# Target logits of the first graph layer made beside the sort, from unsorted edges

## The chip, the cores and the metric

One core of one Trainium2 chip runs the whole kernel. A core has TensorE (PE, matrix products and transposes, its weight loads shown apart as PEld), VectorE (DVE), ScalarE (ACT), GpSimd (POOL) and SyncE (SP), which here issues DMAs. The metric is the device time of one execution in microseconds; the smaller the better. The time given for a kernel is the median of its runs.

## The reference, cut to what matters

Two graph-attention layers over N = 10000 nodes and 5000 edges, then a top-2 mixture of 8 small experts on every node. The layer is called twice, with 8 heads of 96 columns and an ELU behind it, and then with one head of 768 columns. Everything is float32.

```python
def gat_layer(x, W, a_src, a_dst, bias, src, dst, heads, out_c, concat):
    h = (x @ W).reshape(n, heads, out_c)
    al_s = jnp.einsum('nhc,hc->nh', h, a_src)
    al_d = jnp.einsum('nhc,hc->nh', h, a_dst)
    e = jax.nn.leaky_relu(al_s[src] + al_d[dst], 0.2)
    m = jax.ops.segment_max(e, dst, num_segments=n)
    ex = jnp.exp(e - m[dst])
    z = jax.ops.segment_sum(ex, dst, num_segments=n)
    alpha = ex / (z[dst] + 1e-16)
    out = jax.ops.segment_sum(h[src] * alpha[:, :, None], dst, num_segments=n)
    out = out.reshape(n, heads * out_c) if concat else out.mean(axis=1)
    return out + bias
...
h = gat_layer(x, W1, a_src1, a_dst1, b1, src, dst, heads=8, out_c=96, concat=True)
h = jax.nn.elu(h)
out = gat_layer(h, W2, a_src2, a_dst2, b2, src, dst, heads=1, out_c=768, concat=False)
...
x = x + _L0_gnn_ref(_layernorm(x, axis=-1), ...)
x = x + _L0_ffn_ref(_layernorm(x, axis=-1)[None], ...)[0]
```

So an edge needs the layer-normed row of its source (for the message and the source's logit) and, of its target, only eight logits: the target's normed row times W1, folded with the attention vector of each head.

## The kernel before, in words

Four blocks follow each other, with a barrier between two: `order_edges`, `gat_layer_1`, `gat_layer_2`, `moe_ffn`. Each engine has its own instruction list, written out by hand; engines meet only at semaphores. Tiles have 128 partitions (P), the 768 columns are 6 pieces of 128 (KC), the edges are padded to 5120, that is 40 tiles (ET) or 10 groups (EG) of 512.

`order_edges` (the sort) sorts the edges by target without moving rows. TensorE counts targets with 40 one-hot products (line 373), then a rank loop of 20 steps follows: TensorE adds two tiles' one-hots to a running count (line 386) and reads it back for each edge by node (line 392), ScalarE copies the count (line 413), VectorE compares and sums (lines 319 and 324). From the ranks VectorE makes one-hots (lines 332 to 337), and 40 products (line 398) put source, target and position into sorted order, `gidx`. In the same block the weights W1 and W2 are loaded; GpSimd multiplies each with its two attention vectors over the full 128 x 4608 tile (line 255, four times), VectorE folds the products for W1 (line 269) and ScalarE for W2 (line 417). W1 is split into a high and a low half (lines 407 and 359), since a product in float32 is made of three passes of halves: `passes`, line 866.

`gat_layer_1` takes the sorted edges group by group. For a group GpSimd gathers 8 tiles of x, 4 by target and 4 by source (line 539), and each tile's positions (line 541). VectorE takes the moments of a row (lines 773 to 777), GpSimd the deviation (lines 552 to 557), ScalarE normalises (line 656). TensorE turns each tile in six transposes (line 859); ScalarE evicts the high half (line 673), VectorE the low (line 787), to `xd` for the target's tiles, to `xt` for the source's. TensorE makes the logits, two blocks of 18 products from `xd` (256 columns each) and one of 18 from `xt` (512 columns), all into `a_p_lg`. VectorE computes the softmax as two scans with masks (lines 429 to 455), TensorE spreads its two rows of coefficients over the heads' channels (lines 887 and 888), ScalarE copies them to `a_ab`. Then for each of six chunks of 128 columns: 18 products (`a_p_h`), the message (line 795) and the scan over the edges (line 799) on VectorE, the ELU's negative part on ScalarE (lines 695 and 697), its positive part on VectorE (line 804), the join on GpSimd (line 564), and the tail on TensorE: eight thin products for layer 2's logits (line 907) and four transposes back to rows (line 912), which ScalarE copies (line 703) and SyncE stores. This is a pipeline over groups: while group g has its chunks, group g+1 is turned, two `turn`s at most chunks.

`gat_layer_2` does the same for one head. It loads W2 again at its start, in eight pieces (line 1050), ScalarE makes the high half (line 1096) and GpSimd the low half in one instruction (line 1021); VectorE's softmax starts at lines 1131 to 1150. `moe_ffn` is the last and longest stage.

## Time and profile before

| | |
|---|---|
| median of three runs | 1890.95 us (1887.07 to 1891.32) |
| the profiled execution | 1895.49 us, its span 1893.8 us |
| TensorE busy | 1579.6 us, 83% |
| VectorE / ScalarE / GpSimd busy | 63% / 34% / 40% |
| the sort | 0 to 143.3 us |
| layer 1, its first spread | 143.3 to 783.9 us, 210.0 us |
| layer 2, its first value products | 783.9 to 1172.7 us, 851.9 us |
| the experts | 1172.7 to 1893.8 us |

The span runs from the first to the last instruction of one profiled execution; a stage begins where the first instruction behind its barrier stands. The granted clock is a share of TensorE's full speed: 1.00 is 2.4 GHz, 0.50 is 1.2 GHz, and a stretch in between has some of both. In the trace a product in float32 counts as two rows.

### The profile page before, as it was taken

The page shows a single profiled execution, that of the slowest core. Times are in us where ns is not written, and L with a number is a line of the kernel's source. Part 1 is how long each engine was busy: PE and PEld are TensorE (multiplying, and loading weights), DVE is VectorE, ACT ScalarE, POOL GpSimd, SP SyncE. Part 2 cuts the span into 40 slices and gives each one's busy share as a digit, 9 for nine tenths or more (in the row PEclk, how much of TensorE's full clock was granted, in tenths as well). Part 3 has the DMA queues.
Part 4 walks back from the last instruction along what each step waited for, and adds up shares of the span by engine and source line. Part 5 has one row for each costly group of instructions (what it writes and reads, how often), then busy time and mean ns, then how long its engine had stood idle before and what let it go on. Part 6 is the DMA issues. An engine that isn't in the chain of part 4 may idle for free. (4 is left out here: it accounts for less than half of the span.)

```text
span 1893.8 us, 26600 instructions
## 1 busy us (share of the span) xinstructions
PE 1579.6 (83%) x8558; PEld 1331.1 (70%) x8558; DVE 1187.4 (63%) x2468; ACT 649.7 (34%) x1077; POOL 765.6 (40%) x949
## 2 busy tenths in 40 slices
PE   1423789988889889229999996799999999999999
PEld 1312467767667677219999996588888888888888
DVE  7973677667777675165757562556656566565563
ACT  1023344545444453123222220423334334233241
POOL 2425666655556521334332301443343443433430
PEclk7556789988899988659999998799999999999999
DMA  9003224433344311563232313252443433534431
GB/s 189 1 2 81 75 76 96 95 79 64 84 87 95 82 39 38 91 115 101 81 112 83 117 58 130 68 182 100 138 161 108 159 132 116 183 100 131 169 101 67
DMA packets 115394, 188.55 MB, mean 100 GB/s; under 512 B 42306, under 2 KB 73282, under 8 KB 115204
## 3 DMA queue, kind: packets, MB, share of 16 engines
q1 hardware_dynamic: 95492, 109.03, 19.0%
q0 software_dynamic: 19840, 78.75, 16.7%
q8 instruction: 33, 0.54, 0.1%
q14 instruction: 29, 0.24, 0.1%
HBM read 124.66 MB, written 63.06 MB: 99 GB/s over the span
## 5 line engine op out<-in xcount | busy, mean ns | idle before, releaser
L866 PE MATMUL a_p_h<-a_xt,w1s 128*128 128x512 f32 x1080 | 287.0, 414 | 0.0
L1722 PE MATMUL f_p_row<-w1s,f_hs 128*128 128x384 f32 x1440 | 286.9, 338 | 0.0
L1276 PE MATMUL b_p_row<-b_w2s,b_xt 128*128 128x384 f32 x1440 | 275.6, 349 | 0.0
L1706 PE MATMUL f_p_h<-f_xt,w1s 128*128 128x512 f32 x1080 | 269.2, 397 | 0.0
L1276 PEld LDWEIGHTS b_p_row<-b_w2s,b_xt 128*128 128x128 f32 x1440 | 259.2, 193 | 0.4
L1722 PEld LDWEIGHTS f_p_row<-w1s,f_hs 128*128 128x128 f32 x1440 | 252.6, 188 | 0.0
L866 PEld LDWEIGHTS a_p_h<-a_xt,w1s 128*128 128x128 f32 x1080 | 206.3, 198 | 42.1
L1706 PEld LDWEIGHTS f_p_h<-f_xt,w1s 128*128 128x128 f32 x1080 | 198.5, 188 | 42.7
L1433 POOL DMA_INDIRECT f_raw<-layer,f_stage x80 | 77.6, 970 | 234.0 <-PE f_p_t L1670 231.5
L1558 DVE TENSOR_TENSOR f_xt<-f_p_t,f_xt 128x384 fp32r<-128x384 f32 x160 | 88.6, 554 | 111.6 <-ACT f_xt L1471 111.3
L1445 POOL TENSOR_TENSOR f_x<-f_x,f_raw 128x768 f32<-128x768 f32 x76 | 138.6, 1834 | 22.1 <-DMA f_x<-in_x_dram 22.0
L564 POOL TENSOR_TENSOR a_g<-a_neg_part,a_pos_part 128x512 f32<-128x512 f32 x60 | 78.0, 1300 | 165.2 <-ACT a_neg_part L697 164.8
L1621 DVE TENSOR_TENSOR f_res<-f_p_row,f_x 128x384 f32<-128x384 f32 x160 | 88.2, 552 | 56.0 <-PE f_p_row L1722 56.0
L1471 ACT ACTIVATE f_xt<-f_p_t 128x384 fp32r<-128x384 f32 x160 | 78.3, 489 | 121.0 <-PE f_p_t L1670 120.4
L539 POOL DMA_INDIRECT a_raw<-in_x_dram,a_stage x80 | 90.6, 1132 | 67.7 <-POOL a_stage L537 64.9
L1093 ACT ACTIVATE b_xt<-b_agg 128x512 fp32r<-128x512 f32 x60 | 37.9, 632 | 206.7 <-DVE b_agg L1181 206.7
L1670 PE MATMUL f_p_t<-ident,f_raw 128*128 128x128 f32 x480 | 77.9, 281 | 27.4 <-ACT f_raw L1465 27.4
L656 ACT ACTIVATE a_raw<-a_raw,a_nmr,a_rstd 128x768 f32<-128x768 f32 x80 | 77.5, 1017 | 65.2 <-POOL a_nmr L557 65.2
L866 PE MATMUL a_p_lg<-a_xd,v 128*8 128x256 f32 x360 | 63.6, 350 | 42.0 <-DVE a_xd L787 42.0
L541 POOL DMA_INDIRECT a_pstage<-node_pos,a_stage x80 | 86.6, 1082 | 25.9 <-issue 25.0
L859 PE MATMUL a_p_t<-ident,a_raw 128*128 128x128 f32 x480 | 75.6, 300 | 25.6 <-ACT a_raw L656 21.9
L1465 ACT ACTIVATE f_raw<-f_x,f_nmr,f_rstd 128x768 f32<-128x768 f32 x80 | 79.5, 1017 | 49.9 <-POOL f_nmr L1452 49.9
(251 smaller groups left out, 2729.8 us busy)
## 6 DMA issues: line engine op xcount, KB each, us to landing
f_x<-in_x_dram SPq DMA_DIRECT2D x80, 384.0 KB, 5.4
out_dram<-f_res SPq DMA_DIRECT2D x80, 384.0 KB, 5.8
layer<-a_rows SPq DMA_DIRECT2D x60, 256.0 KB, 3.3
layer<-b_rows SPq DMA_DIRECT2D x40, 384.0 KB, 2.3
o_key<-in_dst_dram SPq DMA_DIRECT2D x1, 2500.0 KB, 9.3
o_wraw<-in_L_gnn_W_dram SPq DMA_DIRECT2D x1, 2304.0 KB, 15.2
o_w2raw<-in_L_gnn_W_dram SPq DMA_DIRECT2D x8, 288.0 KB, 18.9
b_weights<-in_L_gnn_W_dram SPq DMA_DIRECT2D x8, 288.0 KB, 10.8
```

What stands on the lines that cost most here:

```text
L539: pool.indirect_dma_start(raw[:, j, :], None, a["x"], bass.IndirectOffsetOnAxis(ap=stage[:, j:j + 1], axis=0)).then_inc(raw_in[j], 16)
L541: pool.indirect_dma_start(pstage[:, j:j + 1], None, d["node_pos"], bass.IndirectOffsetOnAxis(ap=stage[:, j:j + 1], axis=0)).then_inc(pos_i ...
L564: pool.tensor_tensor(g1[:, m % 2, :], neg_part[:, m % 2, :], pos_part[:, m % 2, :], ALU.add).then_inc(g_done, 1)
L866: mm = pe.matmul(out, lhs(x), rhs(y), start=start and i == 0, stop=stop and i == 2, skip_group_check=lint)
L1276: mm = pe.matmul(ROW[u % 4][:, 0:HALF], xt[:, w, x, kk, t * P:(t + 1) * P], w2s[:, y, kk, h * HALF:(h + 1) * HALF], start=kk == 0 and i == ...
L1445: pool.tensor_tensor(x1[:, W, t, :], x1[:, W, t, :], raw[:, t, :], ALU.add).then_inc(added, 1)
L1465: act.activation(raw[:, t, :], x1[:, W, t, :], ACT.Identity, bias=nmr[:, t // 2, t % 2:t % 2 + 1], scale=rstd[:, t // 2, t % 2:t % 2 + 1]) ...
L1471: act.activation(xt[:, W, 0, 3 * (h % 2):3 * (h % 2) + 3, (h // 2) * P:(h // 2 + 1) * P], T[h % 2][:, 0:3 * P].rearrange("p (k j) -> p k j ...
L1558: dve.tensor_tensor(v[:, 1], T[h % 2][:, 0:3 * P].rearrange("p (k j) -> p k j", k=3), v[:, 0].bitcast(F32), ALU.subtract).then_inc(lo_out, 1)
L1621: dve.tensor_tensor(res[:, t, cols], ROW[u % 3][:, 0:HALF], x1[:, w, t, cols], ALU.add).then_inc(row_out, 1)
L1706: mm = pe.matmul(H[(w + m) % 2][:], s["f1"][:, x, kk, m * P:(m + 1) * P], xt[:, w, y, kk, :], start=kk == 0 and i == 0, stop=kk == KC - 1 ...
L1722: mm = pe.matmul(ROW[u % 3][:, 0:HALF], hs[:, x, m, t * P:(t + 1) * P], s["f2"][:, y, m, cols], start=False, stop=m == FC - 1 and i == 2, ...
```

## The change

1. `order_edges` becomes `prepare_edges`. The targets and sources are loaded as rows of 128 and turned by TensorE, so the unsorted target indices are there early. GpSimd gathers the 40 tiles of x by unsorted target into a ring of twelve. Per tile TensorE makes six transposes (`turn`) and six thin products with nine columns, eight folded attention vectors and a column of ones (`product`); ScalarE evicts the turned tile in two halves and squares the raw tile for the variance; VectorE takes means and, in two halves of the edges, the target logits. They go to a table `ald` in device memory. The first six tiles of this pipeline are W1 itself, times the attention vectors laid out by head (`amat`, 16 columns). GpSimd's four products, VectorE's folds and ScalarE's accumulations are gone. The sorting products carry the position of the unsorted edge too, 240 columns instead of 160.
2. In layer 1 a group has four gathers of rows (sources), four of `ald` (eight values a row) and eight of positions. The turns of the target's tiles, their moments, their halves `xd` and their logits are gone; four small products add the gathered target logits to `a_p_lg`. The four turns stand at the first two chunks, the logits at the fourth. ScalarE's normalise of the next group's second pair is now its first instruction in a group's chunks.
3. The ELU is joined by one VectorE instruction, placed between the message and the scan of the next chunk; it stays larger by one, and the bias of later copies takes the one away again.
4. W2's attention vectors are made by TensorE at the start of layer 1, six tiles as for W1; W2's high half is made there by ScalarE, its low half by GpSimd at the end of the first group. Layer 2's load and split of W2 are gone, and the loads of the experts' weights that stood behind them follow at once.

In `prepare_edges` TensorE's list, GpSimd's gathers and ScalarE's square (NT is 46 tiles):

```diff
+        def _(pe):
+            def turn(i):
...
+                for h in range(2):
+                    wait(pe, s_out, 2 * i + h - 1)
+                    for kk in range(3):
+                        mm = pe.transpose(T[h][:, kk * P:(kk + 1) * P], source(i)[:, (3 * h + kk) * P:(3 * h + kk + 1) * P],
+                                          s["ident"][:])
+                    mm.then_inc(s_turned, 1)
+
+            def product(i):
...
+                pe.wait_ge(s_out, 2 * i + 2)
...
+                for kk in range(KC):
...
+                    mm = pe.matmul(out, xcol[:, i % 2, kk, :], weights, start=kk == 0, stop=kk == KC - 1, skip_group_check=True)
+                mm.then_inc(s_prod, 1)
+
+            def tiles(lo, hi):
+                for i in range(lo, hi):
+                    if i + 1 < NT:
+                        turn(i + 1)
+                    product(i)
...
             for u in range(ET // 2):
                 pe.wait_ge(s_table, u + 1)
...
+                if u % 2 == 0:
+                    tiles(KC + EARLY + u // 2, KC + EARLY + u // 2 + 1)
...
-                mm = pe.matmul(p_sort[:, 0:4 * ET], oh_lo[:, t, :], oh_hi[:, t, :, :], start=(t == 0), stop=(t == ET - 1))
+                mm = pe.matmul(p_sort[:, 0:6 * ET], oh_lo[:, t, :], oh_hi[:, t, :, :], start=(t == 0), stop=(t == ET - 1))
...
+            for q in range(ET):
+                if q >= RING:
+                    pool.wait_ge(s_sq, q - RING + 1)
+                pool.indirect_dma_start(ring[:, q % RING, :], None, a["x"],
+                                        bass.IndirectOffsetOnAxis(ap=row_i[:, q:q + 1], axis=0)).then_inc(raw_in[q % RING], 16)
...
+            def square(q):
+                act.wait_ge(s_mean, q // TG + 1)
+                act.wait_ge(s_turned, 2 * (KC + q) + 2)
+                act.activation(ring[:, q % RING, :], ring[:, q % RING, :], ACT.Square, bias=nmean[:, q:q + 1], accum_out=dev[:, q:q + 1]).then_inc(s_sq, 1)
```

The gathers, the join and the order of ScalarE in layer 1, and the load and split in layer 2:

```diff
+            def logits_in(G, W):
+                for j in range(TG):
+                    pool.indirect_dma_start(ald[:, W, j, :], None, d["ald"],
+                                            bass.IndirectOffsetOnAxis(ap=stage[:, W, 8 + j:9 + j], axis=0)).then_inc(ald_in[W], 16)
...
             def scan_chunk(g, w, m):
...
+                dve.tensor_tensor(msg[:], H[m % 2][:], ab[:, w, 1, :], ALU.mult).then_inc(msg_done, 1)
+                if not (isinstance(g, int) and g == 0 and m == 0):
+                    join(g if m else g - 1, (m - 1) % 6)
...
+            def join(g, m):
+                c = 6 * g + m
+                dve.wait_ge(elu_done, c + 1)
+                dve.scalar_tensor_tensor(g1[:, m % 3, :], agg[:, m, :], bp1[:, m:m + 1], g1[:, m % 3, :], ALU.add,
+                                         ALU.max).then_inc(g_done, 1)
...
-                    if nxt and 1 <= m <= 4:
-                        high(g + 1, 1 - w, 2 * m - 1)
-                    if nxt and m == 0:
-                        high(g + 1, 1 - w, 0)
+                    if nxt and m < 2:
+                        if m == 0:
+                            normalise(g + 1, 1 - w, 1)
+                        high(g + 1, 1 - w, 2 * m)
                     if m == 0:
                         ab_copy(g, w)
...
-            pool.wait_ge(w2_hi, 1)
-            pool.tensor_tensor(w2s[:, 1, :, :], weights[:], w2s[:, 0, :, :].bitcast(F32), ALU.subtract).then_inc(w2_lo, 1)
...
-            sp.wait_ge(w2_lo, 1)
...
-            act.wait_ge(w2_in, 16 * HEADS)
-            act.activation(w2s[:, 0, :, :], weights[:], ACT.Copy).then_inc(w2_hi, 1)
```

TensorE in the sort's rank loop, two steps (`o_p_run` is the running count, `o_p_got` what is read back), before:

```order
L386 MATMUL o_p_run<-o_oh_lo,o_dst_hi 80x128 x2
L392 MATMUL o_p_got<-o_table,o_node_oh 128x128 x2
L386 MATMUL o_p_run<-o_oh_lo,o_dst_hi 80x128 x2
L392 MATMUL o_p_got<-o_table,o_node_oh 128x128 x2
L386 MATMUL o_p_run<-o_oh_lo,o_dst_hi 80x128 x2
```

and in the changed kernel, with the tile of x that stands between them (`o_ring` the gathered tile, `o_p_t` the turned one):

```order
L526 MATMUL o_p_run<-o_oh_lo,o_dst_hi 80x128 x2
L532 MATMUL o_p_got<-o_table,o_node_oh 128x128 x2
L464 MATMUL o_p_t<-ident,o_ring 128x128 x6
L485 MATMUL o_p_v<-o_vcat,o_xcol 128x9 x6
L526 MATMUL o_p_run<-o_oh_lo,o_dst_hi 80x128 x2
L532 MATMUL o_p_got<-o_table,o_node_oh 128x128 x2
L526 MATMUL o_p_run<-o_oh_lo,o_dst_hi 80x128 x2
```

Every second step has one tile behind it, ten in all; twelve stand ahead of the loop, nine between it and the sorting products, nine behind those, in the same queue. Before, nothing of x was on TensorE here.

TensorE in layer 1 from the spread (`a_p_ex`) to the target's second logits, before:

```order
L887 MATMUL a_p_ex<-a_expo,headmap 128x512
L888 MATMUL a_p_lg<-a_expo,headmap 128x512
L902 REGISTER_ALU
L907 MATMUL a_p_as<-v,a_g 128x2 x4
L912 MATMUL a_p_ro<-ident,a_g 128x128 x4
L855 REGISTER_ALU
L58 ISA
L859 MATMUL a_p_t<-ident,a_raw 128x128 x6
L866 MATMUL a_p_h<-a_xt,w1s 128x512 x9
L870 ISA
L58 REGISTER_ALU
L866 MATMUL a_p_lg<-a_xd,v 8x256 x18
```

and in the changed kernel, from the spread to the third turn:

```order
L1045 MATMUL a_p_ex<-a_expo,headmap 128x512
L1046 MATMUL a_p_lg<-a_expo,headmap 128x512
L1060 ISA
L58 REGISTER_ALU
L1065 MATMUL a_p_as<-a_v,a_g 128x2 x4
L1070 MATMUL a_p_ro<-ident,a_g 128x128 x4
L1016 REGISTER_ALU
L58 ISA
L1022 MATMUL a_p_t<-ident,a_raw 128x128 x6
L1029 MATMUL a_p_h<-a_xt,w1s 128x512 x9
L1016 REGISTER_ALU
L58 ISA
```

The 18 products from `a_xd` behind the first half chunk are gone, and the next turn stands there instead.

## Rows read from the trace of the kernel before

**Rows 1.** Busy time by stage: window, us, each engine, granted clock, DMA, GB/s.

```profile
0.00:143.32 143.32, 39.13 (x206) 34.23 (x206) 121.35 (x222) 21.27 (x51) 46.97 (x23) 0.61 0.32 63
143.32:209.99 66.67, 28.03 (x138) 17.08 (x138) 33.01 (x66) 21.85 (x36) 41.49 (x76) 0.65 0.37 86
209.99:730.67 520.68, 468.87 (x2545) 363.70 (x2545) 376.16 (x669) 242.88 (x412) 285.69 (x394) 0.92 0.34 77
```

**Rows 2.** Timeline of VectorE in the sort: start, us, instruction, idle before.

```profile
30.40 11.05 DVE L294 SCALAR_TENSOR_TENSOR o_node_oh<-o_key,o_row_start,o_above 80x1280 f32<-80x1280 f32 x1
...
138.02 0.21 DVE L367 TENSOR_SCALAR o_masks<-o_eq 40x128 f32<-40x128 f32 x1
```

**Rows 3.** Timeline of TensorE: layer 1's last group, then layer 2's first turns.

```profile
734.37 1.87 PE L907 MATMUL a_p_as<-v,a_g 128*128 128x2 f32 x8
736.10 1.09 PE L912 MATMUL a_p_ro<-ident,a_g 128*128 128x128 f32 x4
736.85 6.02 PE L866 MATMUL a_p_h<-a_xt,w1s 128*128 128x512 f32 x18
742.70 0.95 PE L907 MATMUL a_p_as<-v,a_g 128*128 128x2 f32 x8
743.51 0.64 PE L912 MATMUL a_p_ro<-ident,a_g 128*128 128x128 f32 x4
743.90 4.37 PE L866 MATMUL a_p_h<-a_xt,w1s 128*128 128x512 f32 x18
...
764.33 0.95 PE L907 MATMUL a_p_as<-v,a_g 128*128 128x2 f32 x8
...
832.14 1.12 PE L1264 MATMUL b_p_t<-ident,b_raw 128*128 128x128 f32 x4 [3.70 <-ACT b_raw L1088]
...
833.90 1.98 PE L1264 MATMUL b_p_t<-ident,b_raw 128*128 128x128 f32 x8
```

**Rows 4.** Busy time in short stretches, the granted clock behind POOL.

```profile
62.00:74.00 12.00, 11.55 (x52) 10.04 (x50) 11.38 (x63) 2.40 (x9) 0.00 (x0) 0.50 0.01 2
767.00:768.00 1.00, 1.00 (x10) 0.88 (x9) 0.21 (x1) 0.97 (x2) 0.00 (x0) 0.86 0.63 185
832.00:836.00 4.00, 3.74 (x16) 2.80 (x16) 2.58 (x3) 1.20 (x3) 0.00 (x0) 0.50 1.37 141
836.00:838.00 2.00, 0.00 (x0) 0.00 (x0) 1.95 (x4) 0.00 (x0) 0.00 (x0) 1.00 1.19 150
```

**Rows 5.** DMA issues: KB each, us from issue to landing.

```profile
o_wraw<-in_L_gnn_W_dram SPq DMA_DIRECT2D x1, 2304.0 KB, 15.2
```

**Rows 6.** Timeline of TensorE in the sort: rank loop and sorting products.

```profile
65.13 0.42 PE L386 MATMUL o_p_run<-o_oh_lo,o_dst_hi 128*80 128x128 bf16 x2
...
69.28 0.42 PE L386 MATMUL o_p_run<-o_oh_lo,o_dst_hi 128*80 128x128 bf16 x2
...
125.46 4.84 PE L398 MATMUL o_p_sort<-o_oh_hi,o_oh_lo 128*128 128x160 bf16 x40 [25.35 <-DVE o_oh_hi L337]
```

**Rows 7.** Timeline of ScalarE: two accumulations in the sort, an eviction pair.

```profile
97.66 0.83 ACT L417 ACTIVATE o_prod<-o_prod 128x768 f32<-128x768 f32 x1
...
98.49 0.83 ACT L417 ACTIVATE o_prod<-o_prod 128x768 f32<-128x768 f32 x1
...
449.57 0.85 ACT L673 ACTIVATE a_xd<-a_p_t 128x384 fp32r<-128x384 f32 x2
```

**Rows 8.** Groups of TensorE in nine periods: busy, mean ns, idle, releaser.

```profile
L859 PE MATMUL a_p_t<-ident,a_raw 128*128 128x128 f32 x426 | 65.8, 296 | 0.0
L866 PE MATMUL a_p_lg<-a_xd,v 128*8 128x256 f32 x324 | 55.9, 344 | 39.5 <-DVE a_xd L787 39.5
```

**Rows 9.** Timeline of VectorE in layer 2's first softmax.

```profile
812.44 0.68 DVE L1147 TENSOR_TENSOR b_expo<-b_p_lg,b_run_max 1x512 f32<-1x512 f32 x1
813.05 9.41 DVE L1148 TENSOR_TENSOR b_expo<-b_run_max 1x512 f32<-1x512 f32 x1
```

**Rows 10.** Timeline of GpSimd in the same stretch.

```profile
812.04 9.87 POOL L1021 TENSOR_TENSOR b_w2s<-b_weights,b_w2s 128x4608 fp32r<-128x4608 f32 x1 [6.36 <-ACT b_w2s L1096]
```

More of the change, by code:

```diff
@@ L280, in _ @@
+            dve.sem_inc(s_rows, 1)
             for n in range(2):
@@ L371, in _ @@
+            mm.then_inc(s_colt, 1)
+            turn(0)
+            tiles(0, KC)
             pe.wait_ge(s_onehot, 1)
@@ L629, in body @@
                 first = isinstance(g, int) and g == 0
-                if not first and nxt:
-                    mask_load(g + 1, 1 - w)
+                if nxt:
+                    mask_load(g + 1)
                 for m in range(6):
@@ L827, in body @@
+            moments(0, 0, 1)
+            dve.wait_ge(w_prod, KC)
+            dve.tensor_copy(v2[:], AS[:, 0:2 * KC].rearrange("p (k n) -> p k n", n=2)).then_inc(v2_out, 1)
+            for j in range(TG):
+                low(0, 0, j)
+            dve.wait_ge(init, 1)
+            moments(1, 1, 0)
+            softmax_max(0, 0)
+            moments(1, 1, 1)
+            softmax_sum(0)
             def body(g, w, nxt, chain):
                 for m in range(6):
-                    if nxt and 1 <= m <= 4:
-                        low(g + 1, 1 - w, 2 * m - 1)
@@ L844, in body @@
-                    scan_chunk(g, w, m)
-                    if nxt and m == 4:
-                        second_()
+                        low(g + 1, 1 - w, 2 * m)
+                    if chain and m == 3:
+                        moments(g + 2, w, 0)
+                    if chain and m == 5:
+                        moments(g + 2, w, 1)
+                    scan_chunk(g, w, m)
+                    if nxt and m < 2:
+                        low(g + 1, 1 - w, 2 * m + 1)
+                    if nxt and m == 3:
+                        softmax_max(g + 1, 1 - w)
@@ L848, in _, with w_turn @@
+                    if nxt and m == 4:
+                        softmax_sum(g + 1)
             groups(dve, body)
+            join(EG - 1, 5)
         @block.tensor
         def _(pe):
-            def turn(G, j):
-                q = 8 * G + j
+            def w_turn(i):
+                for h in range(2):
+                    wait(pe, w_out, 2 * i + h - 1)
+                    for kk in range(3):
+                        mm = pe.transpose(T[h][:, kk * P:(kk + 1) * P], s["wraw"][:, i, (3 * h + kk) * P:(3 * h + kk + 1) * P],
+                                          s["ident"][:])
+                    mm.then_inc(w_turned, 1)
@@ L855, in turn, with w_product @@
+            def w_product(i):
+                pe.wait_ge(w_out, 2 * i + 2)
+                for kk in range(KC):
+                    mm = pe.matmul(AS[:, 2 * i:2 * i + 2], wcol[:, i % 2, kk, :], s["a2"][:, kk, :], start=kk == 0,
+                                   stop=kk == KC - 1, skip_group_check=True)
+                mm.then_inc(w_prod, 1)
+            def turn(G, W, j):
+                q = 4 * G + j
                 pe.wait_ge(normed, q + 1)
+                if isinstance(G, int) and q == 0:
+                    pe.wait_ge(w_out, 2 * KC)
```

831 lines of the change are left out of this document (455 added, 376 removed).

## The prediction

> **What bounds the kernel now.** I read the engine time by stage first [rows 1]. In the sort TensorE is busy for 39 of 143 us and VectorE for 121: the sort is a VectorE chain, and TensorE has about 100 us to spare there. In the nine group periods of layer 1 TensorE is busy for 469 of 521 us, so a period of 520.68 / 9 = 57.9 us is a TensorE period with some 5.8 us of waiting in it. The two prologues are waits: TensorE has 28 of 66.7 us before layer 1's first spread.
>
> Then I asked why the sort's VectorE chain is so long [rows 2]. Its last node comparison, of 80x1280 elements, takes 11.05 us. It stands beside the first of GpSimd's four products of W1 with an attention vector (line 255), and three more such holds follow in the loop and behind it. The change takes these products away, so VectorE's own chain gets shorter by roughly four such holds. It also puts 46 tiles of work on TensorE in that stage (six of W1, forty of x), and the question is how long a tile takes.
>
> **The sort, on TensorE.** A tile is six transposes of 128x128 and six thin f32 products (128x128 stationary, 9 or 16 columns moving). The order shows that they stand in one queue with the count, the rank loop and the sorting products, none beside another, so their times add up. Layer 1's tail has the same two operations: eight rows of a 2-column product and four transposes. One f32 product is two of the trace's rows, since the order has four where the trace counts eight. At the lower clock eight took from 734.37 to 736.10, that is 0.216 us each, and the four transposes 0.75 us [rows 3]. A tile is 12 x 0.216 + 6 x 0.188 = 3.73 us. At the higher clock the same rows give 12 x 0.101 + 6 x 0.098 = 1.80 us [rows 3].
>
> So the granted clock decides. What the trace shows of it [rows 4]: through the whole rank loop it stays at 0.50, with TensorE 11.55 of 12 us busy. After the last layer-1 products, at 764.33, only a tail, transposes and waits follow [rows 3], and the clock falls inside 767 to 768, before the transposes there are over. Against that, a stretch of sixteen rows, twelve of them transposes [rows 3], 3.74 of 4 us busy, ran at 0.50 and was followed by 1.00. In a tile the transposes are 1.1 of 3.73 us, the thin products the rest, which is nearer to the tail than to that last stretch. I take the lower of the two levels (1.2 GHz) for the stage, and keep the higher (2.4) as a rival.
>
> The Trainium skill, "TensorE: Matmul & The Clock Gate", Part 4: PE-mode transpose, says that a transpose does not count as TensorE work in the same way and that the full clock does not come on for it. By that rule alone the tiles run slow for certain; the stretch at 1.00 from 836 on, behind the twelve transposes [rows 4], does not agree, and the measurement decides.
>
> The queue's sum at the low clock: W1 is needed first. Its load took 15.2 us [rows 5], and it is issued early, so I start at 17. Then 46 x 3.73 = 171.6; the 40 count products, about 4.5 (the 40 sorting products, wider, took 4.84 [rows 6]); six thin products for the vector sums, 12 x 0.216 = 2.6; the rank loop, twenty steps of (69.28 - 65.13) / 3 = 1.38 us [rows 6], 27.7; the sorting products with 240 instead of 160 columns, 4.84 x 1.5 = 7.3. Behind the last product stand the copy of its columns, 0.4, four squares of 128x768 that start 0.83 us apart as the accumulations of before do [rows 7], together 3.3, some 1.8 (an estimate: six short rows) for the target logits, and the store with the barrier, which from the mask to the next stage was 143.32 - 138.02 = 5.3 [rows 1, 2]: 10.8. Sum 17 + 171.6 + 4.5 + 2.6 + 27.7 + 7.3 + 10.8 = 241.5, against 143.3: **+98**. Bounds: +85 if the clock rises behind the count and sorting products and for some tiles, +115 if each tile also pays a hand-over of 0.4 us to ScalarE. ScalarE is no limit at this clock: its tile is two evictions, 0.85, and one square, 0.83, together 1.68 us [rows 7]. GpSimd's gathers run ahead by a ring of twelve and are not late either. VectorE's chain, without the holds, is well inside 241 us. SyncE ends the stage with the wait for the two target-logit stores, and that is counted.
>
> **Layer 1, groups.** Of 48 transposes a group loses 24: of 65.8 / 9 = 7.3 us half, 3.65. The products for the target's logits go, 55.9 / 9 = 6.2 us, with the wait ahead of them, 39.5 / 9 = 4.4 us [rows 8]. Four small f32 products per group come, eight rows of about 0.11, 0.9 us. If nothing replaced that wait the period fell by 3.65 + 6.2 + 4.4 - 0.9 = 13.3 us. I do not expect that: the remaining four turns stand at the first two chunks and depend on VectorE's moments, then GpSimd's deviations, then ScalarE's normalise, which is now ahead of ScalarE's other work at the chunk where the spread comes. The join of the ELU moves from GpSimd into VectorE's queue, between the message and the scan, and each tail waits for it, so behind it the next scan and the next tail are queued. Stepping through the engines in the new order I get waits that add some 7 us again. Between -13 (no wait comes) and -2 (all waits come back) I take **-5.9 a period, 9 x -5.9 = -53**, the value nearest to the removed TensorE work without its wait (8.95) less about 3 us of new waiting. VectorE, at 376 of 521 us busy [rows 1], gives up the target's low halves and half the moments, and takes the join: it does not become the bound by its sum.
>
> **Layer 1, prologue.** The target's two product blocks and half the gathers go; six tiles of W2 come ahead of the first turn, 6 x 3.73 = 22 us, mostly beside the wait for the first gathers (TensorE idles for 38.6 us of this stretch [rows 1]). Between 0 and -14 I take **-8**.
>
> **Layer 2.** The change splits W2 already in layer 1. The one VectorE row that took 9.41 us stands beside GpSimd's split of W2, which runs from 812.04 for 9.87 us, and ends 0.6 us behind it [rows 9, 10]; the row ahead of it, of the same shape and kind, took 0.68 [rows 9]. That is 8.7 gone, on the way to the first spread of layer 2. The W2 load ahead of it goes too, but the next weights' loads take its place in the queue, so I add only 3 (0 to 9): **-12**. In layer 1 W2's two halves go to ScalarE and GpSimd at places where they wait; cost none, at most 5 in the prologue. The rest of the kernel is unchanged.
>
> **Sum.** The profiled execution was 1895.49 us, 4.5 above the median of the runs, 1890.95. 1895.5 + 98 - 53 - 8 - 12 = 1920.5, in terms of the median **1916**.
>
> **Rivals.**
> 1. The whole sort at the higher clock. For it: the 832 to 838 stretch. Against it: the rank loop and the tail [rows 3, 4]. Tile 1.80 on TensorE, 1.68 on ScalarE: 17 + 82.8 + 4.5 + 1.3 + 27.7 + 4.8 + 10.8 = 149, +6, and with late gathers +10; prologue -12. 1895.5 + 10 - 53 - 12 - 12 = 1828.5, median 1824: faster. It decides from the point where a tile averages 3.2 us: without tiles the queue's sum is 241.5 - 171.6 = 69.9, and with the 73 us saved later the sort may take 143.3 + 73 = 216.3, which leaves 146.4 / 46.
> 2. The clock goes up for half of the tiles: 23 x 1.93 = 44 less, 1872.
> 3. The new joins fill VectorE so that layer 1 keeps its period (-5 instead of -53), with a slow sort: 1964.
> 4. A sort that is not longer because TensorE's work hides under the VectorE chain: it would need 46 tiles in the 100 us that are free, 2.2 us each, which at the low clock no row supports; it is contained in rivals 1 and 2.
>
> **Chances.** Slow sort as summed 0.64, own range 1885 to 1950; rival 1 0.15; rival 2 0.16; rival 3 0.05. Within 0.3% is about what a measurement of this kernel can't tell from no change, 1885 to 1897 here. Slower: 0.49 + 0 + 0.02 + 0.05 = 0.56. Same: 0.08 + 0.03 = 0.11. Faster: 0.07 + 0.15 + 0.11 = 0.33. The range leaves out about 0.1 on either side: 1836, inside the gap between rivals 1 and 2, to 1956.
>
> **What would show it.** The start of layer 1 at about 241 us instead of 143, TensorE busy nearly all of 20 to 230 us at a granted clock near 0.50, and tiles 3.7 us apart; rival 1 shows a clock near 1.00 there and layer 1 starting at about 150. Spreads 52 us apart in layer 1, the join's VectorE rows close to 0.7 us, and layer 2 reaching its first spread without a 9 us row on VectorE. I am wrong if layer 1 starts before 200 us, or if the period falls below 48 or stays above 56.

## The result, and the profile after

The changed kernel takes 1885.15 us (median of 12 runs, 1876.56 to 1895.74), the kernel before 1891.10 us (12 runs, 1887.07 to 1896.09). The ratio is 0.9972 with a 95% interval of 0.9959 to 0.9985: 0.28% faster, a small gain but a gain, and inside the 0.3% that the prediction counted as no change. The prediction was 1916 us and most likely slower. The time lies in its range; its sign was wrong. The profiled execution of the changed kernel took 1880.87 us, its span is 1878.7 us.

Stage by stage, from the two profiled executions (a stage starts with GpSimd's first instruction behind the barrier; for the experts of the kernel before that is 1169.65, not the 1172.7 of the table further up):

| stretch | before, us | after, us | difference | predicted |
|---|---|---|---|---|
| sort | 143.32 | 232.93 | +89.6 | +98 |
| layer 1 to its first spread | 66.67 | 59.23 | -7.4 | -8 |
| nine group periods | 520.68 | 447.60 | -73.1 | -53 |
| last group of layer 1 | 53.2 | 51.3 | -1.9 | 0 |
| layer 2 to its first value products | 67.95 | 51.9 | -16.0 | -12 |
| rest of layer 2 | 317.8 | 316.3 | -1.5 | 0 |
| experts | 724.1 | 719.5 | -4.7 | 0 |

The table sums to -15.0 (the executions differ by 14.6), and the medians differ by 6: the execution shown before was 4.4 above its median and the one after 4.3 below. Of the experts' -4.7 nothing is explained: the kernels run here spent 719.5 to 724.1 us in that stage, with the same code.

The first three stages of after, busy time by window, with the columns of [rows 1]:

```profile
0.00:232.93 232.93, 203.18 (x1052) 198.37 (x1052) 80.12 (x256) 91.91 (x199) 63.19 (x67) 0.95 0.38 101
232.93:292.16 59.23, 44.73 (x206) 36.25 (x206) 24.58 (x49) 24.79 (x43) 40.49 (x63) 0.59 0.22 62
292.16:739.76 447.60, 413.06 (x2076) 318.72 (x2077) 301.13 (x435) 184.62 (x312) 176.10 (x211) 0.91 0.24 59
```

Against [rows 1] the sort has turned over: VectorE from 121 to 80 us, TensorE from 39 to 203 of 233. In the periods TensorE went from 469 to 413 us and its waiting from 51.8 to 34.5: both fell.

The tiles in the sort, from TensorE's timeline of after (start, us, instruction); six transposes and twelve rows of product are one tile:

```profile
16.63 2.58 PE L485 MATMUL o_p_v<-o_amat,o_xcol 128*128 128x16 f32 x12
19.05 1.52 PE L464 MATMUL o_p_t<-ident,o_w1raw 128*128 128x128 f32 x6
20.37 2.58 PE L485 MATMUL o_p_v<-o_amat,o_xcol 128*128 128x16 f32 x12
...
186.90 2.57 PE L485 MATMUL o_p_v<-o_vcat,o_xcol 128*128 128x9 f32 x12
189.32 6.44 PE L541 MATMUL o_p_run<-o_key,o_oh_lo 128*128 128x240 bf16 x40
195.59 0.82 PE L464 MATMUL o_p_t<-ident,o_ring 128*128 128x128 f32 x6
196.25 1.40 PE L485 MATMUL o_p_v<-o_vcat,o_xcol 128*128 128x9 f32 x12
197.51 0.85 PE L464 MATMUL o_p_t<-ident,o_ring 128*128 128x128 f32 x6
...
207.32 1.40 PE L464 MATMUL o_p_t<-ident,o_ring 128*128 128x128 f32 x6
208.51 2.57 PE L485 MATMUL o_p_v<-o_vcat,o_xcol 128*128 128x9 f32 x12
...
216.81 2.73 PE L485 MATMUL o_p_v<-o_vcat,o_xcol 128*128 128x9 f32 x12 [2.00 <-ACT o_xcol L554]
```

A tile is 20.37 - 16.63 = 3.74 us, as the rows of layer 1's tail had given it. Behind the forty sorting products it is 197.51 - 195.59 = 1.92 us for six tiles, and then slow again. The last product ends at 219.5; layer 1 starts at 232.93.

TensorE's groups in the nine periods of after (busy, mean ns, idle before it and its releaser):

```profile
L1029 PE MATMUL a_p_h<-a_xt,w1s 128*128 128x512 f32 x972 | 255.0, 413 | 0.0
L1065 PE MATMUL a_p_as<-a_v,a_g 128*128 128x2 f32 x416 | 56.0, 256 | 12.1 <-DVE a_g L958 12.1
L1070 PE MATMUL a_p_ro<-ident,a_g 128*128 128x128 f32 x208 | 36.7, 304 | 0.0
L1022 PE MATMUL a_p_t<-ident,a_raw 128*128 128x128 f32 x210 | 36.3, 318 | 13.0 <-DVE a_xt L906 12.9
L1045 PE MATMUL a_p_ex<-a_expo,headmap 8*128 8x512 f32 x18 | 11.0, 695 | 16.8 <-DVE a_expo L937 16.8
L1039 PE MATMUL a_p_lg<-ident,a_ald 128*8 128x128 f32 x72 | 9.4, 273 | 0.0
```

Three more groups of the kernel before, in its nine periods (the thin products and transposes of the tail, and the spread):

```profile
L907 PE MATMUL a_p_as<-v,a_g 128*128 128x2 f32 x416 | 50.1, 242 | 0.0
L912 PE MATMUL a_p_ro<-ident,a_g 128*128 128x128 f32 x208 | 33.4, 284 | 0.0
L887 PE MATMUL a_p_ex<-a_expo,headmap 8*128 8x512 f32 x19 | 12.2, 722 | 20.6 <-DVE a_expo L455 20.6
```

To be read against these and [rows 8]: the target's products (55.9) and their wait (39.5) are gone and the turns have lost 29.5. In their place stand 9.4 us of small products and waits of 12.1 (the tail, for VectorE's join) and 13.0 (a turn, for VectorE's low half). The spread waited 20.6 us before and 16.8 now.

Layer 2's first softmax on VectorE, after (start, us, instruction, idle before it):

```profile
809.41 0.16 DVE L1287 TENSOR_TENSOR b_lsum<-b_raw,b_dlog 128x4 f32<-128x4 f32 x1 [34.05 <-DMA b_raw<-layer,b_stage]
...
812.86 0.67 DVE L1304 TENSOR_TENSOR b_expo<-b_run_max 1x512 f32<-1x512 f32 x1
```

The row of 9.41 us of [rows 9] takes 0.67 us.

### The profile page after: what moved, and what is told of

It is laid out like the page before. It is cut to its first block and busy times, and to the rows that moved or that the text cites. A ratio compares the mean times of both kernels' runs of the same rounds, so it can differ in the third digit from the quotient of the medians.

```text
span 1878.7 us, 26858 instructions
## 1 busy us (share of the span) xinstructions
PE 1699.1 (90%) x9004; PEld 1465.1 (78%) x9004; DVE 1051.4 (56%) x2245; ACT 662.1 (35%) x1133; POOL 656.5 (35%) x788
## 5 line engine op out<-in xcount | busy, mean ns | idle before, releaser
L1430 PE MATMUL b_p_row<-w2s,b_xt 128*128 128x384 f32 x1440 | 273.5, 346 | 0.0
L1430 PEld LDWEIGHTS b_p_row<-w2s,b_xt 128*128 128x128 f32 x1440 | 257.0, 194 | 0.3
L1587 POOL DMA_INDIRECT wraw<-layer,f_stage x80 | 77.6, 970 | 234.4 <-PE f_p_t L1824 231.8
L1599 POOL TENSOR_TENSOR f_x<-f_x,wraw 128x768 f32<-128x768 f32 x76 | 138.6, 1834 | 22.1 <-DMA f_x<-in_x_dram 21.5
L296 POOL DMA_INDIRECT o_ring<-in_x_dram,o_row_i x40 | 52.1, 1302 | 144.2 <-ACT o_ring L560 139.9
L1824 PE MATMUL f_p_t<-ident,wraw 128*128 128x128 f32 x480 | 77.8, 280 | 25.4 <-ACT wraw L1619 25.4
L1619 ACT ACTIVATE wraw<-f_x,f_nmr,f_rstd 128x768 f32<-128x768 f32 x80 | 79.5, 1017 | 47.4 <-POOL f_nmr L1606 47.4
L1824 PEld LDWEIGHTS f_p_t<-ident,wraw 128*128 128x128 f32 x480 | 61.1, 144 | 36.9 <-ACT wraw L1619 27.0
L1065 PEld LDWEIGHTS a_p_as<-a_v,a_g 128*128 128x128 f32 x480 | 68.6, 210 | 26.3 <-DVE a_g L958 15.1
L1353 DVE SCALAR_TENSOR_TENSOR b_rows<-b_p_row,b_rz,b_bias 128x384 f32<-128x384 f32 x80 | 48.2, 603 | 60.3 <-PE b_p_row L1430 59.4
```

What stands on the lines that cost most here:

```text
L1430: mm = pe.matmul(ROW[u % 4][:, 0:HALF], xt[:, w, x, kk, t * P:(t + 1) * P], w2s[:, y, kk, h * HALF:(h + 1) * HALF], start=kk == 0 and i == ...
L1587: pool.indirect_dma_start(raw[:, t, :], None, d["layer2"], bass.IndirectOffsetOnAxis(ap=stage[:, W, t:t + 1], axis=0)).then_inc(raw_in[t], 16)
L1599: pool.tensor_tensor(x1[:, W, t, :], x1[:, W, t, :], raw[:, t, :], ALU.add).then_inc(added, 1)
L1619: act.activation(raw[:, t, :], x1[:, W, t, :], ACT.Identity, bias=nmr[:, t // 2, t % 2:t % 2 + 1], scale=rstd[:, t // 2, t % 2:t % 2 + 1]) ...
L1824: mm = pe.transpose(T[h % 2][:, kk * P:(kk + 1) * P], raw[:, t, (3 * (h % 2) + kk) * P:(3 * (h % 2) + kk + 1) * P], s["ident"][:])
```

## The experiments

Each kernel is the changed one with the edit shown. The kernel before ran beside them each time, and ratios are to it; its median there was 1892.5 to 1895.5 us. The changed kernel itself gave 0.9972 above and 0.9920 when it ran again (further down), two intervals that do not meet. So a difference of half a per cent between two of these kernels is not read from their totals, but from the stage in which they differ.

### What the tiles in the sort cost, and why

**Without the target's forty tiles.** The target logits are stored as zeros; the gathers, tiles, squares and moments are left out.

```diff
-        NT = KC + ET
+        NT = KC
```

> Leaves out the 40 tiles of x in the sort (their gathers, transposes, thin products, evictions and squares) and stores zeros as target logits, so the output is not the layer's. Theory A (the sort is TensorE's queue, its tiles add up): without 40 tiles of 3.74 us, some of them faster at the end, the stage falls from 233 us by about 138 to some 95, and the kernel from 1885 to about 1747. Theory B (VectorE's chain or the loads set a floor close behind the tiles): the stage stays above 120 us, the kernel above 1770.

Measured: 1772.2 us, ratio 0.9344 (0.9318 to 0.9371); layer 1 starts at 120.01. So the rest of the stage, W1's tiles included, is 23 us shorter than the sort of the kernel before, and the forty tiles cost 113 us on top of it. The start is what B said and not A's 95.

**Dense products in each tile.** Products nobody reads, 128x368 bf16, 26 at the start and two in each tile:

```diff
+            def heat(bank, n):
+                for _ in range(n):
+                    pe.matmul(bank[:, 144:512], dense[:, 0:P], dense[:, 144:512], start=True, stop=True, ...)
+                heat(p_v if i < KC else L[q // TG % 2], 2)
```

> The changed kernel with dense bf16 products of 368 columns whose result nobody reads: 26 ahead of the first tile, while TensorE waits for W1, and two in each of the 46 tiles. Theory A (tiles are slow because transposes and thin products alone leave TensorE at 1.2 GHz): with the dense products the clock rises, a tile's turn takes 0.65 and its product 1.26 us as behind the sorting products, a tile with its two dense products 2.2 instead of 3.74 us, the sort loses about 60 us and the kernel comes to 1825. Theory B (the granted clock of 1.00 that the profile shows for the sort is true, and the rate is set by something else): tiles get 2 x 0.15 to 0.3 us longer, and the kernel is 14 to 28 us slower, 1899 to 1913.

Measured: 1887.3 us, 0.9973 (0.9948 to 0.9998), layer 1 starts at 235.16. TensorE's timeline in that run (start, us, instruction, idle before it):

```profile
47.17 0.85 PE L466 MATMUL o_p_t<-ident,o_ring 128*128 128x128 f32 x6
47.86 0.47 PE L472 MATMUL o_p_v<-o_dense 128*128 128x368 bf16 x2
48.17 1.40 PE L492 MATMUL o_p_v<-o_vcat,o_xcol 128*128 128x9 f32 x12
52.63 1.51 PE L466 MATMUL o_p_t<-ident,o_ring 128*128 128x128 f32 x6 [3.05 <-ACT o_xcol L563]
53.93 0.82 PE L472 MATMUL o_p_v<-o_dense 128*128 128x368 bf16 x2
54.55 2.57 PE L492 MATMUL o_p_v<-o_vcat,o_xcol 128*128 128x9 f32 x12
```

From 13.5 to 48 us the same tile, with the dense work in it, takes 2.25 us instead of 3.74. At 52.63 TensorE has waited 3.05 us for ScalarE, and from there on a tile with its two products is 56.97 - 52.63 = 4.34 us: the extra work is paid and the speed is gone. That wait comes from VectorE's first means, which stood behind a wait for the counts; ScalarE's square waited for them. The next three kernels have that instruction ahead of the wait.

**Three, six and four products a tile**, and four, six and six in eight of the ten steps of the rank loop that have no tile.

```diff
+            means(0)
             dve.wait_ge(s_off, 1)
...
-            means(0)
+                heat(p_v if i < KC else L[q // TG % 2], 4)
...
+                elif (EARLY + u // 2) % TG != TG - 1:
+                    heat(L[(EARLY + u // 2) // TG % 2], 6)
```

> Dense products that nobody reads as in e2, now three in each tile and four in those rank-loop steps that have no tile (but for those where the bank is still being read), and VectorE's first copy of means ahead of its wait for the node offsets, because in e2 the clock fell when TensorE stood 3 us behind that copy. Theory A (the clock was lost by that wait, and stays up without it): granted clock near 1.00 from 30 us on, tiles of 2.4 us, the sort ends near 175 instead of 226 us, the kernel near 1830. Theory B (the rank loop, or three dense products, are not enough): the clock falls again in the loop, from there tiles of 4.6 us, the kernel between 1870 and 1900.

> As e8 with six dense products in each tile and six in the rank-loop steps. Theory A: the clock stays up also where e8 loses it; tiles of 2.8 us, the sort ends near 195 us, the kernel near 1850. Theory B: the clock falls all the same, tiles of 5.5 us at the low clock, the kernel above 1930.

> As e9 with four dense products in a tile instead of six, and six in the rank-loop steps without a tile. Theory A (once the clock is up, four hold it up as six do): tiles of 2.6 instead of 2.9 us, the sort 10 us shorter than in e9, the kernel near 1842. Theory B (four are as little as three in e8): the clock falls on the way, the kernel at 1860 or above.

Measured: three, 1863.59 us, 0.9838 (0.9815 to 0.9861), layer 1 starts at 204.88; six, 1852.25 us, 0.9782 (0.9754 to 0.9810), at 194.25; four, 1846.59 us, 0.9759 (0.9739 to 0.9779), at 193.94. Busy time from 50 to 80 us (columns as in rows 1, the granted clock behind POOL): three, then four, and a tile of four on TensorE's timeline.

```profile
50.00:80.00 30.00, 29.82 (x149) 27.16 (x148) 5.03 (x25) 12.34 (x28) 7.30 (x7) 0.56 0.39 103
```

```profile
50.00:80.00 30.00, 30.00 (x257) 27.27 (x256) 12.63 (x61) 17.89 (x44) 9.27 (x10) 1.00 0.46 130
```

```profile
60.32 0.79 PE L472 MATMUL o_p_l<-o_dense 128*128 128x368 bf16 x4
60.94 1.40 PE L492 MATMUL o_p_l<-o_vcat,o_xcol 128*128 128x9 f32 x12
62.20 0.85 PE L466 MATMUL o_p_t<-ident,o_ring 128*128 128x128 f32 x6
62.89 0.79 PE L472 MATMUL o_p_l<-o_dense 128*128 128x368 bf16 x4
```

TensorE is as busy in both stretches, at 0.56 and at 1.00, with 149 and 257 instructions. With four products a tile takes 62.89 - 60.32 = 2.57 us, its thin products 62.20 - 60.94 = 1.26 of it, where the bare tile took 3.74. With three the clock fell at 49.75 with no wait ahead of it. So at least 39 us of the sort's +90 came from the lower of the two levels, at which TensorE stood while it was busy throughout: with most of the tiles at the higher one the stage ends 39 us sooner in spite of the added work.

### Where the groups' 73 us came from

**The changed kernel once more**, as a second profile of it.

> The changed kernel as it is, beside the others of this job, to compare them on one chip. Every theory: 0.997 of the kernel before, first spread near 292 us, period 49.7 us.

Measured: 1882.94 us, 0.9920 (0.9893 to 0.9946), layer 1 from 234.26, a period of 50.0 us. The stages of the first profile come again.

**The join back on GpSimd**, VectorE making the positive part behind a chunk's message:

```diff
+            def join(g, m):
+                pool.wait_ge(pos_ready, c + 1)
+                pool.wait_ge(elu_done, c + 1)
+                pool.tensor_tensor(g1[:, m % 3, :], g1[:, m % 3, :], agg[:, m, :], ALU.add).then_inc(g_done, 1)
```

> The changed kernel with the ELU joined on GpSimd again: VectorE adds the bias and clips in place behind the next chunk's message, with a copy of the carried column, and GpSimd adds the exponential part. Theory A (layer 1's shorter period comes from the target's tiles that are gone): the period stays within 1 us of 49.7, the kernel within 8 us of 1885. Theory B (the join on VectorE gave what the prediction missed, 20 us over nine periods or more): the period is 52 or more, the kernel above 1903.

Measured: 1957.86 us, 1.0344 (1.0301 to 1.0387); period 57.9 us, and the tail waits 71.9 us for GpSimd's join in the nine periods. That does not undo the move fairly: the positive part came one chunk late, and the join stood behind whole blocks of gathers. It shows only what a badly placed join costs. So a second one, with the positive part right behind the scan, and four gathers a chunk, as before had it:

```diff
+                dve.tensor_scalar(pos_part[:, m % 2, :], agg[:, m % 2, :], s["b1col"][:, m:m + 1], 0.0, ALU.add,
+                                  ALU.max).then_inc(pos_ready, 1)
...
+                    if chain and m in (3, 4):
+                        positions_in(g + 2, w, 4 * (m - 3), 4 * (m - 2))
```

> The changed kernel with the join laid out as before the change: VectorE makes the positive part right behind the scan into its own buffer, with a copy of the carried column, GpSimd adds the two parts, and its sixteen gathers of a group stand four to a chunk between the joins. Theory A (the shorter period comes from the target's tiles that are gone; the late position of the join in the first attempt made its 8 us a group): the period is 49 to 51 us, the kernel within 10 us of the changed one. Theory B (taking the join from GpSimd made the part of the gain that was not predicted, 2 us a period or more): the period is 52 us or more and the kernel at least 18 us slower than the changed one.

Measured: 1888.15 us, 0.9964 (0.9951 to 0.9978), period (734.9 - 280.8) / 9 = 50.5 us. TensorE's groups with a wait, in its nine periods:

```profile
L1078 PE MATMUL a_p_as<-a_v,a_g 128*128 128x2 f32 x416 | 53.4, 250 | 8.8 <-POOL a_g L710 8.2
...
L1035 PE MATMUL a_p_t<-ident,a_raw 128*128 128x128 f32 x210 | 37.4, 324 | 25.0 <-DVE a_xt L922 25.0
...
L1058 PE MATMUL a_p_ex<-a_expo,headmap 8*128 8x512 f32 x20 | 12.2, 689 | 13.5 <-DVE a_expo L953 13.5
```

Waits of 47.3 us against 41.9. The period is at most half a microsecond longer, if at all: in the profiles whose layer 1 is the changed kernel's it is 49.7 to 50.4. So the move of the join did not make the gain. What is left for it is the target's work that went, by the sums of the rows; no run put that work back. (In this execution the first tiles of the sort ran at the short durations and the sort ended at 222.75, so its total says less than its period.)

**Dense products ahead of the spread and the last tail.**

```diff
+                wait(pe, ab_out, 2 * g)
+                warm(EX, 4)
...
+                if m == 5:
+                    warm(RO, 4)
```

> The changed kernel with four dense 512-column products that nobody reads ahead of each spread and four ahead of the tail that follows it, where TensorE waits 1.9 and 1.3 us a group. Theory A (the clock falls in the stretch of spread, tail and turn because nothing dense is in it, and 3 to 4 us a period go to the low clock): the period falls from 49.8 to 46 to 48 us, the kernel 15 to 35 us faster. Theory B (the stretch is set by the chain over VectorE and ScalarE, the clock is not what ends it): the period stays or grows by up to 1 us.

Measured: 1894.76 us, 1.0004 (0.9986 to 1.0022), period (749.6 - 293.5) / 9 = 50.7 us. The four products fill the wait ahead of the spread, but behind it TensorE still waits 1.52 us for the join (at 445.24), the tail there still takes 1.87 us, and the second four products take their 0.9 us where nothing was waiting. It was not the spread's wait that the clock fell behind.

**The next group's second normalise later**, behind the spread's copies and the first ELU on ScalarE:

```diff
-                        if m == 0:
-                            normalise(g + 1, 1 - w, 1)
                         high(g + 1, 1 - w, 2 * m)
                     if m == 0:
                         ab_copy(g, w)
                     if not (first and m == 0):
                         elu(g if m else g - 1, (m - 1) % 6)
+                    if nxt and m == 0:
+                        normalise(g + 1, 1 - w, 1)
```

> The changed kernel with ScalarE's normalise of the next group's second pair behind the copies of the coefficients and the ELU of the first chunk instead of ahead of them. Theory A (the prediction's: normalise in the first place makes the spread's copies and the join late, the waits of some 7 us that it expected come from there): the wait ahead of the tail gets shorter, the period falls by 1 us or more. Theory B (the new order costs nothing, the waits it brings are the turns' either way): the turn's wait grows by as much, the period stays within 0.5 us of 49.8 or grows.

Measured: 1869.99 us, 0.9873 (0.9857 to 0.9890), period (723.4 - 290.6) / 9 = 48.1 us. ScalarE's timeline around one spread, first of after, then of this run (start, us, instruction, idle before it):

```profile
442.74 1.95 ACT L774 ACTIVATE a_raw<-a_raw,a_nmr,a_rstd 128x768 f32<-128x768 f32 x2 [9.33 <-POOL a_nmr L689]
444.59 0.84 ACT L782 ACTIVATE a_xt<-a_p_t 128x384 fp32r<-128x384 f32 x2
445.33 0.59 ACT L797 ACTIVATE a_ab<-a_p_ex 128x512 f32<-128x512 f32 x1
```

```profile
437.77 0.60 ACT L797 ACTIVATE a_ab<-a_p_ex 128x512 f32<-128x512 f32 x1 [3.61 <-PE a_p_ex L1045]
438.81 0.60 ACT L799 ACTIVATE a_ab<-a_p_lg 128x512 f32<-128x512 f32 x1 [0.44 <-PE a_p_lg L1046]
441.37 0.72 ACT L805 ACTIVATE a_g<-a_agg,a_negb 128x512 f32<-128x512 f32 x1 [1.96 <-DVE a_agg L952]
442.12 0.63 ACT L807 ACTIVATE a_g<-a_g 128x512 f32<-128x512 f32 x1
442.65 1.93 ACT L774 ACTIVATE a_raw<-a_raw,a_nmr,a_rstd 128x768 f32<-128x768 f32 x2
```

In after ScalarE stands 9.33 us in front of the normalise, for GpSimd's factor, while TensorE starts the spread at 438.08; the copy of its product starts at 445.33, 7.25 us later. In this run the spread starts at 436.62 and its copy 1.15 us later, and the normalise does not wait. TensorE's groups in its nine periods:

```profile
L1065 PE MATMUL a_p_as<-a_v,a_g 128*128 128x2 f32 x416 | 56.7, 258 | 14.4 <-DVE a_g L958 14.4
...
L1022 PE MATMUL a_p_t<-ident,a_raw 128*128 128x128 f32 x210 | 34.7, 311 | 0.0
L1045 PE MATMUL a_p_ex<-a_expo,headmap 8*128 8x512 f32 x19 | 11.7, 695 | 19.4 <-DVE a_expo L937 19.4
```

The turn's 13.0 us are gone; 4.9 of it come back at the tail and the spread, 8.1 or 0.9 a period stay away, and the rest of the 1.6 us is in shorter rows (the chunks' products 255.0 to 251.5, the turns 36.3 to 34.7). The period is outside the 49.7 to 50.4 of the other profiles, and stays so in the two runs further down that have this edit (48.3 and 48.0). So the wait that the prediction feared was there, and its order was worth 1.6 us a period.

### What layer 2's start was worth

**W2 split in layer 2 again**, from the W2 that the sort has loaded; the experts' loads wait for the split.

```diff
+            act.activation(w2s[:, 0, :, :], weights[:], ACT.Copy).then_inc(w2_hi, 1)
...
+            pool.tensor_tensor(w2s[:, 1, :, :], weights[:], w2s[:, 0, :, :].bitcast(F32), ALU.subtract).then_inc(w2_lo, 1)
```

> The changed kernel with W2 split at the start of layer 2 again, ScalarE's high half and GpSimd's low half in one instruction, and the loads of the experts' weights behind it; W2's own load is not brought back. Theory A (the hold of VectorE behind GpSimd's split was on the path): layer 2's first value products start 8 to 12 us later, the kernel is near 1895. Theory B (the path there was the wait for the gathered rows, which W2's load had shared the queues with): less than 4 us later, the kernel near 1887.

Measured: 1880.68 us, 0.9927 (0.9904 to 0.9950); layer 2 takes 366.8 us where the changed kernel's two profiles have 368.2 and 370.4. The split holds VectorE again, at another row (818.15, 7.61 us). But the rows of x come 14.5 us behind the stage's start instead of 18.4, while the experts' loads are not yet in the queues, and the first value products come 51.4 us behind it, against 51.9 and 52.1 in the two profiles of the changed kernel. Behind the rows it takes 36.9 us, against 33.5 in the changed kernel and 34.9 in the next run, where only the loads are late: at this row the hold costs 2 to 3.4 us, and the earlier rows make up for it.

**The experts' loads later:**

```diff
+            sp.wait_ge(shifted, 1)
             for h in range(EXPERTS):
```

> The changed kernel with the loads of the experts' weights in layer 2 behind the first group's shifted logits, so that they no longer share the queues with the first gathers. Theory A (in the changed kernel the first rows come 18 us after the start of layer 2 instead of 14 because these loads stand beside them): the first softmax starts 3 to 4 us earlier and the kernel is 3 to 4 us faster. Theory B (the gathers' issue on GpSimd sets it, 1.26 us each): no difference, within 2 us.

Measured: 1882.89 us, 0.9950 (0.9932 to 0.9967). The rows come 14.3 us behind the start, 4 us earlier, as A said, and the value products 49.2 us behind it, some 3 us earlier. But layer 2 as a whole takes 368.4 us and is no shorter, as B said.

### The two edits that gained, together

**Four dense products a tile and the later normalise**, and the same with the experts' loads later. Both are made of the edits shown above.

> Both edits at once: four unread dense products a tile in the sort (six in the empty rank steps), and the second normalise of the next group behind ab_copy and elu. Theory A, the two terms of the sum are independent (the one acts in the sort, the other in the nine periods): layer 1 starts at about 194 us, a period is about 48.1 us, and the time is that of the dense products alone, 1846.6, less 9 x 1.6 = 14: about 1832. Theory B, the later normalise gained through the state the clock was in when layer 1 was entered, so that behind a fast sort nothing is left to gain: the period stays at about 49.7 and the time at 1843 to 1848.

> As the run of both edits, and layer 2's experts' loads issued behind the first softmax's shift, so that layer 2's rows come 4 us earlier. Theory A, the rows are not what layer 2's first groups wait for in the end: same time within 3 us as both edits without it, layer 2 as long as before from its start to the MoE stage (368 us). Theory B, the 4 us are worth their length once the order in layer 1 has changed: 4 us less, about 1828.

Measured: 1831.49 us, 0.9692 (0.9643 to 0.9741), and 1825.57 us, 0.9641 (0.9621 to 0.9662). Both are faster than either kernel. Of the first, busy time in the sort and TensorE's groups between its first and last spread:

```profile
0.00:189.88 189.88, 162.68 (x1310) 145.41 (x1310) 80.20 (x256) 87.60 (x199) 63.95 (x67) 0.92 0.47 124
```

```profile
L1076 PE MATMUL a_p_as<-a_v,a_g 128*128 128x2 f32 x416 | 56.6, 258 | 15.3 <-DVE a_g L969 15.3
...
L1033 PE MATMUL a_p_t<-ident,a_raw 128*128 128x128 f32 x210 | 35.3, 314 | 0.1
```

The sort ends at 189.88, the period is 48.3 us and the turn's wait 0.1 us: each edit does what it did alone, and the sum of the two, 1832, is met. The terms are independent (A). Whether the later loads add something stays open: the two intervals overlap, and layer 2's 371.1 and 368.3 us lie among the 366.8 to 373.1 that it took in the other runs.

## Why the prediction was wrong

The sum said +25 us for the profiled execution, the measurement -14.6. It is the difference of two large terms, and both erred to the same side. With the measured groups in place of the predicted ones the sum would have been +5, with the measured sort as well -3: it took both to turn the sign. Layer 2 (-5.5 in all), the experts (-4.7, not explained) and the last group (-1.9) make up the rest.

- **Groups, -53 predicted, -73 measured: the step that failed.** It is the sentence "Stepping through the engines in the new order I get waits that add some 7 us again". The removed work was near to what was said: by TensorE's lines, turns -29.5, target products -55.9, small products +9.4, together -8.4 a period (8.95 predicted), and the wait of 39.5 us went, -4.4. The waits that came for it are 12.1 + 13.0 - 3.8 = 21.3 us, 2.4 a period and not 7. The tail and its rows run slower (+9.2, 1.0 a period), the other products 0.5 shorter, and some 1.8 come back because rows overlap less with their neighbours (the rows' sum is above the busy time by 56.4 us before and 40.7 after), which leaves -8.1. Between -13.3 and -2 the value was put nearer to the upper end; the middle, -7.7, would have been nearly right. The mechanism that I had named was there, and only its size was off: the run with the later normalise gains 1.6 us a period.
- **Sort, +98 predicted, +90 measured.** The tile was right to 0.01 us (3.73 and 3.74), and the lower level for most of the stage too. What was missing is that the forty sorting products raise the clock for the six tiles behind them: 6 x (3.74 - 1.95) = 10.7 us. The bound of +85 named that case, and I left it out of the sum. The first tile also began at 13.75 and not at 17; the end was 13.4 us behind the last product, not 10.8, and some 3 us more went into the queue. The Trainium skill, "TensorE: Matmul & The Clock Gate", Part 4: PE-mode transpose, says that a transpose does not count as TensorE work in the same way and that the full clock does not come on for it. The 3.74 us of forty tiles agree, though the transposes are only 1.3 us of it; the six tiles behind the sorting products show transposes at the short duration once other products have raised the clock, and in two other profiles four tiles had it with nothing but transposes and thin products ahead of them (last section).
- **Rivals.** In this profile the tiles as they stand ran fast only for those six, so rivals 1 and 2 did not come. How many do so differs between executions of the same sort: in eight profiles 4 to 10 of the 46 tiles, with the stage's end at 222.6 to 234.5 us, never near rival 2's half; the joins did not fill VectorE (301 of 448 us), so rival 3 did not. With dense products between, most of the sort does run with the short rows, and the stage then takes 190 to 196 us where rival 1 had 149 without them.
- **Layer 2, -16 measured for -12.** I gave 8.7 us to VectorE's held row. By the rows before and after that is right (the row took 9.41 us and takes 0.67), and the missed part is the load: the rows of x come 18.4 us behind the start instead of 25.7, 7.3 us where I put 3 (0 to 9); 8.7 + 7.3 = 16.0. This is an account of two profiles. The run with the split back in layer 2 does not show the 8.7 by itself: its value products start as early as without the split, since its rows come 3.9 us sooner and the hold falls on another row, where it costs 2 to 3.4 us. That the 7.3 are W2's own load, which stood ahead in the queue, is argued and not shown, as no run loaded W2 in layer 2 again.
- **Layer 1's prologue**, -7.4 for -8, and W2's split, at no price there, were as said.
- **Its own signs.** Layer 1 starts at 233 us and a period is 49.7: neither bound (200; 48 to 56) was crossed. The sign turned without any of the named failures, by 20 us in one term and 8 in another, so these signs were set too wide to catch it.

## What to carry to other kernels

When a forecast is the difference of two terms of 100 us each, the sign hangs on the size of their small parts; a wait that is only stepped through in the head deserves a value near the middle of its bounds, and a wide chance on either side. Where a VectorE chain is replaced by transposes and thin products on TensorE, their price is best taken from the same rows at the lower clock, as most of the tiles here ran there unless dense products stood between them. An instruction whose input comes late from another engine belongs behind the ones whose input is already there, also in a queue that seems idle: here that was worth 1.6 us in each of nine periods.

## What the runs showed of the hardware

The granted clock cannot be taken from its column everywhere. One stretch of the sort, of after and of the run with two dense products a tile:

```profile
80.00:110.00 30.00, 30.00 (x146) 29.40 (x145) 6.70 (x42) 12.97 (x31) 6.20 (x7) 1.00 0.27 80
```

```profile
80.00:110.00 30.00, 30.00 (x140) 27.80 (x139) 11.09 (x69) 10.04 (x25) 3.87 (x5) 0.50 0.21 60
```

The column reads 1.00 and 0.50, and in both stretches the twelve rows of thin product take 2.57 us, which is 1.40 where the clock is truly the higher. In the trace of after the column stays at 1.00 from the start to its first change, behind the sorting products; up to there it says nothing, and the duration of a known row does. The run with the later normalise has the same sort as after, the same 2.57 us and 30.00 us of TensorE in this stretch, and reads 0.50.

Unread dense products changed the level at which TensorE ran. With six a tile (and six in the empty steps) all tiles but the last ran with the short rows; with four the level fell once on the way, behind a wait of 2.44 us at 127.41, for four tiles (in the two later runs with four it fell as well, in part at other places); with three it fell three times (49.75, 93.70 and 140.14); and with two a wait of 3.05 us was followed by the long rows for most of the stage.

The level did not follow from the list of instructions alone. In the run with the join back on GpSimd as before, whose sort is the changed kernel's, TensorE began like this:

```profile
13.71 3.09 PE L464 MATMUL o_p_t<-ident,o_w1raw 128*128 128x128 f32 x12 [8.13 <-DMA o_w1raw<-in_L_gnn_W_dram]
16.59 1.71 PE L485 MATMUL o_p_v<-o_amat,o_xcol 128*128 128x16 f32 x12
18.15 0.85 PE L464 MATMUL o_p_t<-ident,o_w1raw 128*128 128x128 f32 x6
```

The level rose at about 17 us, behind nothing but transposes and thin products, and the first four tiles had the short rows; in after the same rows took 2.58 and 1.52 us. The first run with the join on GpSimd did the same, the other profiles of this sort did not. What decided it was not found.

VectorE was held at a short row while GpSimd worked on a large tile: 9.41 us in the kernel before [rows 9, 10] and 7.61 us for a 128x4 row where the split stood in layer 2 again (GpSimd from 815.82 for 9.91 us, the row from 818.15 to 825.76); without it the first row took 0.67 us. The row ahead of the first one, of the same shape but with one operand from PSUM, ran beside GpSimd in 0.68 us. The Trainium skill, "SBUF — State Buffer", section "SBUF: two separate sides", says that VectorE and GpSimd share a pair of ports as an exclusive lock for a whole instruction; the two holds, each as long as what was left of GpSimd's instruction, agree.
